# Linear-attention phase: group sizes of the second expert dispatch (2,2,2,2,2,2,2,1,1) become (2,2,2,2,2,2,1,1,1,1)

**Profile.** One profiled execution on the slowest core, in us unless ns is written; L12 is line 12 of the kernel. 1 busy time (PEld: TensorE's weight loads), 2 busy tenths in 40 slices (PEclk: granted clock), 3 DMA queues, 4 the chain that ended last, 5 costly groups with the idle time before them and its releaser, 6 DMA issues. The chain is left out here.

```text
span 1436.5 us, 22713 instructions
## 1 busy us (share of the span) xinstructions
PE 1144.3 (80%) x5928; PEld 696.6 (48%) x5928; DVE 856.5 (60%) x2489; ACT 756.9 (53%) x1712; POOL 725.8 (51%) x912
## 2 busy tenths in 40 slices
PE   1889988898989888881899993898888607999940
PEld 0333333333333333330788883665556406888830
DVE  1677777777777787514344443899888633444422
ACT  1267767676767676540455552556655304555520
POOL 3211234343333362224477775238888774777764
PEclk9999989999989899755899997899999758999985
DMA  4335353243323333101677774212211126777748
GB/s 153 58 51 117 49 117 76 58 68 59 69 56 65 60 75 62 23 16 62 193 218 224 225 220 125 71 45 67 68 33 43 40 83 184 217 221 225 216 156 273
DMA packets 106319, 159.51 MB, mean 111 GB/s; under 512 B 23557, under 2 KB 54938, under 8 KB 106192
## 3 DMA queue, kind: packets, MB, share of 16 engines
q1 hardware_dynamic: 88912, 123.93, 34.0%
q0 software_dynamic: 17280, 34.13, 7.3%
HBM read 91.05 MB, written 47.26 MB: 96 GB/s over the span
## 5 line engine op out<-in xcount | busy, mean ns | idle before, releaser
L927 DVE TENSOR_REDUCE a_neg_max<-a_max 128x1 f32<-128x512 f32 x512 | 338.9, 682 | 116.3 <-PE a_max L685 113.2
L843 ACT ACTIVATE a_probs<-a_score 128x512 f32<-128x512 f32 x512 | 295.9, 596 | 136.4 <-PE a_score L708 134.4
L1298 POOL DMA_INDIRECT token_rows<-f_y_rows,f_rows x284 | 279.1, 983 | 137.2 <-issue 89.2
L708 PE MATMUL a_score<-q_stack,k_stack 64*128 64x512 f32 x512 | 237.2, 516 | 19.7 <-ACT a_probs L843 18.9
L685 PE MATMUL a_max<-k_stack,q_stack 64*128 64x512 f32 x512 | 235.4, 517 | 5.0 <-DMA k_stack<-a_k_lo 4.1
L1255 DVE TENSOR_TENSOR f_act<-f_silu,f_main 128x256 f32<-128x256 f32 x142 | 59.7, 421 | 232.6 <-ACT f_silu L1228 232.6
L708 PEld LDWEIGHTS a_score<-q_stack,k_stack 64*128 64x128 f32 x512 | 94.6, 207 | 190.6 <-ACT a_probs L843 142.1
L720 PE MATMUL a_pv<-a_probs,a_v_ones 128*32 128x512 f32 x1024 | 162.8, 710 | 0.2
L489 POOL DMA_INDIRECT sorted_rows<-a_r_rows,a_r_places x128 | 124.2, 970 | 65.0 <-issue 35.5
L1185 PE MATMUL f_main<-f_x_turned,f_weights 128*128 128x256 f32 x568 | 148.8, 385 | 0.0
L489 POOL DMA_INDIRECT sorted_rows<-b_r_rows,b_r_places x128 | 129.4, 1011 | 37.3 <-issue 37.0
(11 more groups left out here) (280 smaller groups left out, 2069.2 us busy)
## 6 DMA issues: line engine op xcount, KB each, us to landing
f_weights<-packs SPq DMA_DIRECT2D x142, 312.0 KB, 3.1
f_rows<-sorted_rows SPq DMA_DIRECT2D x142, 132.0 KB, 2.7
q_stack<-a_q_hi SPq DMA_DIRECT2D x64, 128.0 KB
k_stack<-a_k_hi SPq DMA_DIRECT2D x64, 128.0 KB
b_pair<-token_rows SPq DMA_DIRECT2D x32, 256.0 KB, 3.0
f_pair<-token_rows SPq DMA_DIRECT2D x32, 256.0 KB, 3.8
token_rows<-f_y_rows,f_rows POOLq DMA_INDIRECT x284, 3.1
x_all<-in_x SPq DMA_DIRECT2D x16, 256.0 KB, 5.5
```

The lines of the kernel that those rows point to most:

```text
L708: pe.matmul(score_ps[i % 2][:, :], stacked_head(k_stack, q, h)[:, c * P:(c + 1) * P], stacked_head(q_stack, q, h), start=True, stop=True). ...
L843: act.activation(probs[i % (2 * BURST)][:, :], score_ps[i % 2][:, :], ACT.Exp, scale=HEAD ** -0.5)\
L927: dve.tensor_reduce(neg_max[:, h, c:c + 1], max_ps[j % 3][:, :], AX.X, ALU.max, negate=True)\
L1298: pool.indirect_dma_start(out=dispatch.token_rows[:, :], out_offset=bass.IndirectOffsetOnAxis(ap=rows[n][:, c, AT_ID:AT_ID + 1].bitcast(U3 ...
```

**Timings so far.**

| | before |
|---|---|
| median of 3 runs | 1441.98 us |
| lowest and highest | 1418.71 and 1443.33 us |
| profiled execution, own time | 1438.27 us |
| its span | 1436.5 us |
| granted TensorE clock, mean | 0.892 |
| TensorE busy | 1144.3 us (80%) |
| VectorE busy | 856.5 us (60%) |
| ScalarE busy | 756.9 us (53%) |
| GpSimd busy | 725.8 us (51%) |
| L489, scatters of the second dispatch | 128, 129.4 us busy, mean 1011 ns |
| L489, idle just before them | 37.3 us, of it issue 37.0 us |

**Task.**

```python
# x is [16, 512, 128] float32; the four sublayers follow one another
x = x + attn_a(layernorm(x))     # softmax attention, 8 heads
x = x + ffn(layernorm(x))        # 8 experts, top 2 of each token
x = x + attn_b(layernorm(x))     # linear attention, 64 heads of 2
x = x + ffn(layernorm(x))        # the same experts, routed anew

# ffn, for the tokens xt
scores = softmax(xt @ gate_w.T)
topk_w, topk_idx = top_k(scores, 2)
topk_w = topk_w / (sum(topk_w) + 1e-20)
out = sum over experts e of combine[:, e] * ((silu(g) * u) @ w2[e])   # g, u = halves of xt @ w1[e]
```

**Modification.** One tuple changes. In the second dispatch sequences 12 and 13 become two groups of one where they were one group of two. The dispatch then has ten groups where it had nine, and the groups of the last sequences get other buffers.

```diff
-GROUPS = (Groups(2, 2, 2, 2, 2, 1, 1, 1, 1, 1, 1), Groups(2, 2, 2, 2, 2, 2, 2, 1, 1))
+GROUPS = (Groups(2, 2, 2, 2, 2, 1, 1, 1, 1, 1, 1), Groups(2, 2, 2, 2, 2, 2, 1, 1, 1, 1))
```

**After the run.** Change in run time: +1.5%.

| | before | after |
|---|---|---|
| median of 8 runs each | 1433.97 us | 1446.91 us |
| lowest and highest | 1418.71 and 1444.65 us | 1435.82 and 1454.50 us |
| ratio, 95% interval | | 1.0149 [1.0087, 1.0210] |
| profiled execution, span | 1436.5 us | 1437.0 us |
| granted TensorE clock, mean | 0.892 | 0.896 |

The ratio, here and in the experiments, counts only the runs of each kernel within 1.5% of its fastest, here four of the eight of before (median 1425.6 us) and all eight of after, while the medians of all runs in the table lie 12.9 us, or 0.90%, apart. So the kernel became slower by 0.9 to 1.5%, by how the runs are counted. The two profiled executions are nearly equal all the same, so the totals must be taken apart first. The barrier behind each phase is line 1829. Here are its rows on SyncE, from the view of that line, in the profile of before and then in that of after.

What follows compares the result with a forecast made beforehand. It took GpSimd, issuing the last 32 scatters of the linear phase, to set the time there. Adding 12.5 + 1.5 + 0.5 = 14.5 us to 1442 us gave 1456.5 us, range 1438 to 1467 us.

Steps and rivals of the forecast that it cites:

- That nothing could be gained: End of linear phase: earlier choices for sequence 12 fill nothing, its scatters standing behind the shift of 15 on GpSimd.
- The size of the wait: ScalarE's rows of sequence 14 wait for the last scatter of 11 to land, 12 to 13 us later; counted as 12.5 us.
- The strongest way to over 2% slower: Scatters land some 7 us later, both buffer waits grow by 7 us: 29 us or more, 1472 us; chance of slower 0.06.
- The added choice: Exponentials and choices added for sequence 12 lengthen bodies 13 and 14 by 1 to 2 us; counted as 1.5 us.
- The wait of 15: Rows of sequence 15 wait for the scatters of 12, behind about 24 other scatters: 0 to 1 us, counted as 0.5 us.

**Why the prediction was right, and where its sum was off.**

**The main cause.** Splitting the pair shifted the row buffers of the last sequences by one. Sequence 14 got the buffer of sequences 10 and 11, whose last scatter is issued one body later than 14's rows are due. In the changed kernel ScalarE waited for that scatter to land, TensorE idled 14.44 us, and with it the output projection of sequence 15, the normalization of 15, and the 32 scatters that stand behind that on GpSimd came late. GpSimd idled 13.26 us where it had idled 1.66 us. From the normalization of sequence 12 to the phase's barrier the time went from 86.6 to 98.9 us. With a fourth buffer, all else as in the change, it was 87.2 us. In the kernel before with nothing but this wait added it was 99.4 us, of which 11.5 us were added from the normalization of 14 to that of 15, and 1.3 us, unexplained, behind the last scatter. These two runs show the cause from both sides.

**That nothing could be gained.** The prediction said that the earlier choice of sequence 12 fills no gap, since its scatters stand behind the shift of 15, GpSimd's part of that sequence's normalization, in GpSimd's order. That held: the 32 scatters took 39.22 us from first to last start, against 39.23 us before. Its other half, that the places of 12 would be ready in good time, was shown by a run that put these eight scatters ahead of the shift: all of them ran in the idle time and gave back 9.7 us of the 12.3 us. So the loss is time in which GpSimd could have issued and the fixed order kept it from it.

**The size of the wait.** The prediction gave it 12.5 us. Measured from the normalization of 14 to that of 15, it added 11.2 us (25.48 in place of 14.28). The term was too large because the landing was taken as 3.1 us, or up to 1 us more, from the scatters of the expert phase, read over a whole kernel; in its own place it was 2.36 us from the issue of the last scatter to the rows that wait for it, and 2.40 us in the kernel where only sequence 15 waits. With 2.36 us the prediction's own working (issue of the last scatter of 11, its landing, less the start of 14's rows before) gives 1138.62 + 2.36 - 1129.53 = 11.45 us, and the kernel before with this wait alone measured 11.5 us. The strongest way to over 2% slower, a landing some 7 us later, did not happen. Its sum was off as well: 14.5 and twice 7 are 28.5 us, hence 1470.5 us and not 1472, which is just under 2%. The page "DMA: Bandwidth & Descriptors" of the Trainium skill (Anatomy of one DMA — SWDGE (gpsimd) path) fits a DMA issued by GpSimd with 2.0 us plus its bytes over 436e3 per us; for the 67.6 KB of one scatter (128 rows of 528 bytes) that would be an estimate of 2.16 us. The 2.36 us measured here agree with it to 0.2 us.

**The added choice.** It was given 1.5 us, in bodies 13 and 14. The shift of 14 came 1.4 us late relative to that of 12 (27.9 in place of 26.5 us). None of it lies between the shifts of 12 and 13 (13.74 and 13.73 us), all of it between those of 13 and 14 (14.18 and 12.80 us). There VectorE idled 1.12 us until ScalarE, behind the added exponential and a second table load of 1.28 us, delivered the features (L1486), and it was busy for 12.01 us with the added steps of choice, where it had been for 10.12 us. As a cost in the end the term hardly exists: with four buffers the shift of 14 was 1.8 us late, but that of 15 then followed 1.3 us sooner than before, and 0.6 us was left. The traces show where the 1.3 us lie, and it is not in the choices. On GpSimd one operation of the shift of 14 took 0.20 us there and 0.86 us before; why, no run shows. On TensorE the transposes and the logits of 14 took 0.63 and 1.43 us there and 1.08 and 1.84 us before. The transposes of before ran at a granted clock of 0.50, the level of 1.2 GHz, after TensorE had idled 5.23 us; those with four buffers ran at 1.00, 2.4 GHz, after 2.77 us. From the start of the transposes to the end of the logits that is 0.7 us.

**The wait of 15.** It was given 0.5 us. The run in which it alone was left cost nothing behind it: 45.9 us from the normalization of 15 to the barrier, with the wait and without. The reason given was right: 24 scatters stand ahead of its own. The margin was small. In the changed kernel the places of 14 were ready at 1162.57, and the first scatter that needs them, the 17th, began at 1164.34, 1.8 us later. The last two stores of padding, which wait for the chain of 15 too, were issued from 1181.65 on, 1.6 us ahead of the last scatter; before, all eight were issued by 1170.9.

**The total.** In the trace the terms are 1.4 us for the added choice, 11.2 us for the wait of 14, and 0.3 us less behind the normalization of 15, together 12.3 us or 0.86% of the span, where the sum was 14.5 us. The median of all eight runs rose by 12.9 us (0.90%), and when the same kernel was timed again it lay 9.7 us (0.67%) above that of 25 runs of the kernel before. Both lie around the 12.3 us of the trace. The ratios 1.0149 [1.0087, 1.0210] and 1.0105 [1.0049, 1.0161] are formed from fewer runs (for the first, the median of before is then 1425.6 us) and come out higher. So the times need no cost beyond the one that the trace shows. The predicted 1456.5 us lay 9.6 us above the 1446.9 us measured, and 8.0 us of that come from the start at 1442 us, the median of three runs, which was 1434 us with eight. That the forecast of about 1% was met is due to the mechanism. That the range held, although the start was 8 us too high, is due to its width.

**What to carry to other kernels.**

Regrouping work renumbers everything that takes its buffer from the group number; write down, for each user of a buffer, who held it before and when that one's DMA lands, and compare with when the new user is due. A wait for a buffer is priced by what stands behind it in the program order of the engines that block: 14.5 us of it cost nothing at the last sequence and over 11 us at the one before. Where a phase ends in a queue of DMA issues, anything that may go ahead of a late instruction on that engine should stand ahead of it: eight scatters moved forward gave back 9.7 us here.

**What the runs showed of the hardware that was not expected.**

Together with the clock the total varies by more than this change moves it. Among the eight timed runs of the changed kernel the two shortest had a mean granted clock of 0.899 (spans of 1433.7 and 1435.6 us) and the two longest 0.889 and 0.882 (1450.5 and 1452.4 us). The attention phase, the same code each time, took from 659.6 to 680.2 us over seven profiles; its granted clock from 20 to 640 us was 0.94 in the shortest and 0.90 in the longest.

It reaches single bodies too. These are windows over about one body, that of sequence 12, in the second profile of the changed kernel and then in that of the kernel before (columns: window, length, busy time and count of each engine, granted clock, DMA share, GB/s).

```profile
1080.00:1095.00 15.00, 11.95 (x48) 8.56 (x47) 6.49 (x17) 8.23 (x17) 10.19 (x13) 0.77 0.11 36
```

```profile
1088.00:1100.00 12.00, 10.47 (x55) 7.57 (x54) 8.15 (x19) 8.36 (x17) 9.47 (x13) 1.00 0.12 39
```

From the shift of 11 to that of 12 the one took 14.8 us at a granted clock of 0.77 and the other 12.3 us at 1.00. The first profile of the same changed kernel also had 1.00 there and 12.5 us. TensorE had idled 3.05 us ahead of the transposes of sequence 11's rows where the clock dipped, and 1.53 us in that first profile. So the change does not by itself bring the dip. But all four profiles with a dip (0.77 three times and 0.69) are of kernels with the new group sizes, and neither of the two with the old sizes has one; five profiles against two are too few to tell this from chance. The times of the kernel with four buffers, which has the new sizes and a median 0.9 us below that of the kernel before, speak against a lasting cost. Reading the experiments from the shift of 12 on kept the dip out.
